# Another spread of the attention scores over an image's slots, with the maxima's transposition and one tile's turn of q and k a slot later

### What is the reference?

```python
h = patchify(x) @ W.T + b                       # 64 x 196 x 192
n = layernorm(h)
q, k, v = heads(n @ wq.T + bq) * 16 ** -0.5, heads(n @ wk.T + bk), heads(n @ wv.T + bv)
q, k = p_rope(q), p_rope(k)                     # rotation of half of each head's numbers
h = h + merge(softmax(q @ k.T) @ v) @ wo.T + bo
n = layernorm(h)
top = argmax(n @ Wg + bg)                       # one of 4 experts per token
h = h + expert[top](n)                          # gelu(n @ W1 + b1) @ W2 + b2, hidden size 768
```

### What was edited?

The scores of the next image go two and one per slot in turn over slots 0 to 7. In slots with more than one head, the first goes ahead of the slot's transposed scores and the others behind its jobs, as before. `trM` goes from slot 9 to slot 10, in which `shift` already is. For the second tile of a step, `trQ` and `mid` go from slot 14 to slot 15 (slot 3 of the next step), and `low` from 16 to 17.

```diff
-S_IN_SLOT = [1, 1, 1, 1, 2, 1, 3, 2, 0, 0, 0, 0]
+S_IN_SLOT = [2, 1, 2, 1, 2, 1, 2, 1, 0, 0, 0, 0]
 S_HEADS = [list(range(sum(S_IN_SLOT[:s]), sum(S_IN_SLOT[:s + 1]))) for s in range(NH)]
...
 MAKE = (dict(patchA=0, patchB=2, badd=2, bn=2, aggr=2, norm=4, trH=5, qk=6, trQ=9, mid=10, low=11),
-        dict(patchA=4, patchB=4, badd=4, bn=4, aggr=4, norm=6, trH=8, qk=10, trQ=14, mid=14, low=16))
+        dict(patchA=4, patchB=4, badd=4, bn=4, aggr=4, norm=6, trH=8, qk=10, trQ=15, mid=15, low=17))
...
-MAXIMA = (("negmax", 9), ("trM", 9), ("shift", 10))
+MAXIMA = (("negmax", 9), ("trM", 10), ("shift", 10))
```

### Where does the old version spend its time?

The page is one execution under the profiler, slowest core; times in us unless marked ns, Lnnn a source line. Parts: engine busy times, 40 slices in busy tenths (PEclk is TensorE's granted clock), DMA queues, the critical chain, the costliest instruction groups (busy, mean ns, idle before and its releaser), DMA issues. The chain is left out here.

```text
span 2044.4 us, 50573 instructions
## 1 busy us (share of the span) xinstructions
PE 1788.5 (87%) x14276; PEld 1500.2 (73%) x14277; DVE 1188.1 (58%) x3728; ACT 845.1 (41%) x1918; POOL 1013.7 (50%) x1555
## 2 busy tenths in 40 slices
PE   5679888989888899989889988898719999999997
PEld 4567676676667667677676766676519999999997
DVE  2347675867667586766757676686633444444442
ACT  2345554545455455545545554554402222222221
POOL 5334454454455445455544554543124565556664
PEclk9789898998989899898988998898759999999999
DMA  4543444443444444444433344434011111111111
GB/s 137 122 110 98 103 105 91 112 89 102 88 98 111 78 109 91 105 88 105 114 80 103 84 111 85 102 76 109 24 29 34 41 41 39 41 37 39 39 41 28
DMA packets 169210, 165.49 MB, mean 81 GB/s; under 512 B 122186, under 2 KB 138550, under 8 KB 168754
## 3 DMA queue, kind: packets, MB, share of 16 engines
q1 hardware_dynamic: 152466, 142.30, 29.6%
q0 software_dynamic: 13440, 19.84, 3.5%
q10 hardware_dynamic: 3072, 0.61, 0.2%
HBM read 113.50 MB, written 48.92 MB: 79 GB/s over the span
## 5 line engine op out<-in xcount | busy, mean ns | idle before, releaser
L967 DVE TENSOR_REDUCE nmax<-s_bank 98x2 f32<-98x392 f32 x768 | 418.1, 563 | 196.5 <-PE s_bank L643 163.4
L829 ACT ACTIVATE prob<-st_bank 98x392 f32<-98x392 f32 x768 | 371.0, 494 | 338.4 <-PE st_bank L661 306.6
L643 PE MATMUL s_bank<-kst,qst 96*98 96x196 bf16 x1536 | 261.0, 263 | 83.0 <-DVE nmax L967 69.8
L661 PE MATMUL st_bank<-qst,kst 98*98 98x196 bf16 x1536 | 276.3, 263 | 49.8 <-DMA qst<-nT 38.2
L643 PEld LDWEIGHTS s_bank<-kst,qst 96*98 96x98 bf16 x1536 | 161.5, 128 | 186.6 <-DVE nmax L967 115.7
L1329 PE MATMUL h_bank<-xnT,w_now 97*128 97x128 f32 (+1 forms) x2448 | 295.2, 277 | 1.3 <-ACT xnT L1366 1.3
L1329 PEld LDWEIGHTS h_bank<-xnT,w_now 97*128 97x128 f32 (+1 forms) x2448 | 291.3, 193 | 2.2 <-ACT xnT L1366 2.1
L1374 ACT ACTIVATE hT<-h_bank 128x768 f32<-128x768 f32 x102 | 82.7, 811 | 391.4 <-PE h_bank L1329 391.4
L661 PEld LDWEIGHTS st_bank<-qst,kst 98*98 98x98 bf16 x1536 | 168.5, 132 | 92.9 <-DMA qst<-nT 37.4
L1338 PE MATMUL y_bank<-x_sb,hT 128*128 x1224 | 217.4, 328 | 1.5 <-DVE y L1445 1.1
L1090 POOL TENSOR_TENSOR qkT<-qkT,part 96x448 f32<-96x448 f32 x112 | 116.7, 1042 | 197.4 <-ACT part L738 197.1
(11 more groups left out here) (116 smaller groups left out, 2821.7 us busy)
## 6 DMA issues: line engine op xcount, KB each, us to landing
x_sb<-xT_dram SPq DMA_DIRECT2D x112, 336.0 KB, 3.2
parts<-part SPq DMA_DIRECT2D x384, 73.5 KB, 3.0
qst<-parts SPq DMA_DIRECT2D x384, 73.5 KB, 2.3
kst<-parts SPq DMA_DIRECT2D x384, 73.5 KB, 2.3
token_rows<-h SPq DMA_DIRECT2D x16, 594.1 KB, 4.8
w_sb<-w_dram SPq DMA_DIRECT2D x1, 2304.0 KB
x_sb<-w_dram SPq DMA_DIRECT2D x1, 2304.0 KB
qst<-nT ACTq DMA_DIRECT2D x128, 4.6 KB
```

Of the source, the lines that this page charges most:

```text
L643: mm = pe.matmul(s_bank[hd % S_BANKS][0:QC, k * TOK:(k + 1) * TOK], qst[0:SK, f, s, k * QC:(k + 1) * QC], kst[0:SK, f, s, :], start=True, ...
L661: mm = pe.matmul(st_bank[hd % 2][0:QC, k * TOK:(k + 1) * TOK], kst[:, i, s, k * QC:(k + 1) * QC], qst[:, i, s, :], start=True, stop=True)
L829: act.activation(prob[:, prob_of(i, slot), :, :], st_bank[slot % 2][0:QC, 0:2 * TOK].rearrange("p (k t) -> p k t", k=2), ACT.Exp, scale=fl ...
L967: dve.tensor_reduce(nmax[:, :, stack_of(hd)], s_bank[hd % S_BANKS][0:QC, 0:2 * TOK].rearrange("p (k t) -> p k t", k=2), AX.X, ALU.max, neg ...
```

### How long did it take before?

| | |
|---|---|
| time, median of 3 runs | 2047.06 us (2037.55 to 2054.13) |
| the profiled execution's own time | 2046.38 us |
| its span | 2044.4 us |
| mean granted TensorE clock | 0.921 |
| TensorE busy, 100 to 1400 us | 1156.22 us of 1300 |
| VectorE, ScalarE, GpSimd busy in the same stretch | 880.72, 670.56, 637.35 us |
| TensorE busy, 1430 to 2044 us | 547.33 us of 614 |

### What was expected?

TensorE was taken to set the pace in the attention stage, with short waits per image. 85 us of waits less 42 and 30 gave 13 us gained, 2047 - 13 = 2034 us, range 1995 to 2070.

### Faster or slower?

The kernel now needs 3.6% more time.

| | before | after |
|---|---|---|
| median, 4 runs each | 2043.3 us (2037.55 to 2054.13) | 2119.41 us (2109.05 to 2123.69) |
| ratio of the times, with 95% interval | | 1.0359 [1.0299, 1.0419] |
| span of the profiled execution | 2044.4 us | 2121.7 us |
| mean granted TensorE clock | 0.921 | 0.892 |

A forecast was written before the change was run, and what follows sets the result against it.

The forecast's parts named there:

- Up to 85 us of waiting can go: Attention stage: TensorE's waits for row maxima (slots 6, 7), 64.7 us, and split maxima (slot 9), 20.4 us, can go.
- The later shift costs 42 us: The copy to nT comes behind slot 10's exponential; rows of qst leave 0.86 us later: 51 us in full, 42 taken.
- The third head in slot 1 waits for a bank, 0.5 us in each image, 30 us: Slot 1: VectorE reaches the first maxima late, so the third head waits 0.5 us in 59 images: 30 us, partly hidden.
- The second tile's later turn costs nothing: Moving the second tile's turn only moves ScalarE's stall from slot 2 to slot 3; given nothing in the sum.
- The strongest way to slower is the shift's delay: Shift's delay costs 51 us, early waits 30, only 55 of 85 go: 2073 us; over 1% slower has chance 0.24.

### Why was the prediction wrong?

The measured outcome is 3.6% slower (2119.41 against 2043.3 us), where the prediction had 2034 us and a small gain. The main cause: with three heads in place of five in slots 6 and 7, TensorE arrives at the transposition of the first tile's q and k in slot 9 before GpSimd has rotated them. It waits 42.3 us there in all, up to 1.7 us at a time, and in most of the groups the granted clock then falls to half in the slots behind. The new spread of the heads alone made the kernel slower by 1.57% (ratio 1.0157 [1.0086, 1.0229]). With that one transposition of q and k moved to slot 10, and the split of its result on ScalarE to slot 11, the new kernel took 2010.69 us on a chip where the old one takes 2054.79: a ratio of 0.9779 [0.9715, 0.9843] in place of 1.0359.

- *Up to 85 us of waiting can go.* This step failed. The prediction took TensorE's waits for the row maxima, which it placed mainly in slots 6 and 7, and for the split maxima ahead of their transposition as time to be won. The place was read rightly in the main: in slots 6 to 9 the waits for the row maxima are 2.79 us in a group of four images before, 0.40 with the new spread alone, and 1.60 in the new kernel (means from the traces). The waits for the maxima did go down in all: those of the scores from 64.7 to 53.6 us, those of the transposition from 20.4 us to nothing. The new spread alone doesn't shorten the latter: with it they grow from 22.2 to 31.6 us (100 to 1480 us), as TensorE comes to slot 9 sooner. But in two images of a group they stood between the first tile's product in slot 6 and its turn in slot 9, a path that takes its own time whatever TensorE does: ScalarE's copy and GpSimd's four operations last 2.76 us in the old kernel (449.41 to 452.17) and 2.88 us in the new (481.02 to 483.90). TensorE was only 0.51 us behind its end. So some 0.5 us in an image was to be had in the first two images of a group; what was taken out beyond that came back as a wait for the rotation.
- *The clock wasn't in the sum.* It can be most of the loss: by the mean granted clocks of 0.921 and 0.892 the time at half clock went from 323 to 458 us, and at most half of the difference, 68 of the 77 us of longer span, is that. The waits were only exchanged: in the first image of a group two short ones of 0.49 and 0.66 us, apart, for one of 1.64 us, and time at half clock in that image went from 3.37 to 9.23 us. The runs show the fall going with the waits. Of fourteen first images, those with more than 0.5 us at half clock in slots 6 to 11 are one in the old kernel (1.14 us of TensorE's waits in slots 6 to 9, in two pieces), none with the maxima's transposition alone moved (0.98 us, two of 0.49), eight with the spread alone (1.39 us, a wait of some 1.0 for the split maxima and one of some 0.4 for the rotation right behind), ten in the new kernel (1.64 us in one), and none in the new kernel with the transposition of the first tile's q and k moved to slot 10 (no wait in these slots). In the second images of a group a wait of 1.1 us for the rotation was followed by such a fall in three of fourteen. The Trainium skill, "TensorE: Matmul & The Clock Gate", Part 1, says that a hardware monitor sets the engine's clock, full or half, by how busy the engine has been recently; the traces agree in kind, as these counts show.
- *The later shift costs 42 us.* The mechanism was right, the size was not, and in this kernel it didn't show: the rows of `qst` cost 27.3 us after, no more than before. With the maxima's transposition alone in slot 10 they cost 58.2 in place of 35.1 us, so 23 us, just what that transposition's wait had been (22.2 us). That move alone gives a ratio of 1.0014 [0.9977, 1.0051]. In the new kernel TensorE is held in slot 9, so the rows have landed more often: with the transposition of the first tile's q and k moved out of that slot they cost 48.5 us again.
- *The third head in slot 1 waits for a bank, 0.5 us in each image, 30 us.* Partly right. Slots 0 to 2 of the second and the fourth image have a new wait for the maxima of 0.33 and 0.42 us (means from the trace), those of the first 0.79 in place of 0.69, the third none that shows: some 16 x (0.33 + 0.42 + 0.10) = 14 us, an estimate for 16 groups.
- *The second tile's later turn costs nothing.* This failed too. Alone it costs 1.0124 [1.0088, 1.0159], and none of it is in the moved ScalarE work: with GpSimd's subtraction `low` left in its old slot the ratio is 0.9982 [0.9954, 1.0009]. A slot later that subtraction runs beside VectorE's routing, whose multiply then takes 1.05 us in place of 0.19, and TensorE waits for the row maximum behind it: in the third image of a group 1.61 and 0.93 us with the turn alone, in place of 0.41 and 0.92. In the new kernel it ate the spread's gain there: that image waits 1.60 us for maxima in slots 6 to 9, and 0.40 with the subtraction put back, which made that image 2.14 us shorter. The whole new kernel with the subtraction put back took 1.0278 [1.0228, 1.0328] of the old one, so this is the smaller part of the loss.
- *The strongest way to slower is the shift's delay.* It named the wrong wait, and its price of 2073 us, which had no term for the wait for the rotation or for the clock, was too low.

Alone, the spread comes to +1.57%, the maxima's transposition to +0.14 and the second tile's turn to +1.24%, together +2.95%, beside +3.59% for all (each plus or minus 0.4 to 0.7%). They add up roughly, though the spread and the transposition work on the same slot.

What stays open: the first three slots of a group's first image grew from 6.43 to 8.07 us (means of the fourteen), with 4.33 us at half clock in place of 2.08. Over 16 groups that is some 26 us, a third of the 77, and it isn't part of the main cause as it is told above. Two more heads' scores now fall in these slots (some 0.35 us each), but the new kernel with the first tile's transposition in slot 10 has them too and takes 6.64 us there; the spread alone takes 8.27 us. Why the clock is lower there wasn't followed further. How much of the loss is the waits themselves and how much the clock's was bounded, not measured, as no run held the clock. The transposition to slot 10 of the first tile also takes work out of slot 9 and changes what overlaps GpSimd's subtraction of line 1090, so the 5.6% that it gains on the new kernel isn't the rotation wait's price alone: a group's third image, which had no such wait, got 2.45 us shorter by it, its first 4.57 and its second 1.36.

### What carries over to other kernels?

Before counting a wait as time to be won, look at what the other engines meanwhile make of the next thing that the waiting engine needs: the gain ends at the slack of the next input (here 0.5 us), and the excess came back there. When work is taken out between a producer and its consumer in a fixed order, move the consumer back as well; here that one slot turned 3.6% slower into 2.2% faster. And when a GpSimd operation is moved, check which VectorE operations with two SBUF inputs it will then run beside, however short they are.

### What did the runs show of the hardware?

- One wait of TensorE of 1.6 to 1.7 us in slot 9 was followed in three of four images by slots 10 and 11 with a granted clock of 0.53 to 0.59 that lasted some 6 us in place of 3.5; waits of 0.49 and 0.66 us apart, in slots 7 and 9, were followed by 1.00. Short waits aren't safe everywhere: in the third image of a group, waits of 0.41 and 0.92 us in slots 6 and 7 were followed by half clock in 13 of 14 groups already in the old kernel (8.71 us of that image's 23.89).
- VectorE's two-input operations on SBUF lasted about as long as the rest of GpSimd's operation where they met: a multiply of 28 numbers per partition took 1046 ns (median) in place of 186 beside GpSimd's subtraction of 1.03 us, a scan 558 in place of 216 beside the rotation (both with the second tile's turn alone moved). The cast at line 974, of one input, took up to 0.61 us beside the rotation in the new kernel, in place of 0.18 (over 0.5 in 21 of its 64 executions); others ran beside the rotation and took 0.18. The row maxima from PSUM had 563 ns before and after.
